# Attention written out for all 128 steps, with the partial sums copied in one piece

## The edit

All 128 steps are written out on TensorE, ScalarE and VectorE, and the steps of GpSimd too, so that no loop, no branch and no register stands in their waits; SyncE keeps its loops. ScalarE copies `o_ps` in one instruction over 113 partitions into one tile in place of two over 49. GpSimd first copies the upper half of that tile down to `half` and then adds it. VectorE forms a step's negated maxima right behind the step's last coarse tile, before the first one of the next step. The wait on the coarse banks reaches back three places throughout.

```diff
-        self.ot, self.quarter = [sb(f"ot{n}", [32 + self.ROWS, QB]) for n in range(2)], sb("quarter", [self.ROWS, QB])
+        self.ot, self.half, self.quarter = sb("ot", [3 * 32 + self.ROWS, QB]), sb("half", [32 + self.ROWS, QB]), sb("quarter", [self.ROWS, QB])
...
     def add_halves(self, eng, s):
 
+        upper = 32 + self.ROWS
         eng.wait_ge(self.ot_ready, s + 2)
-        eng.tensor_tensor(self.ot[0][:, :], self.ot[0][:, :], self.ot[1][:, :], ALU.add).then_inc(self.half_ready, 1)
+        eng.tensor_copy(self.half[:, :], self.ot[2 * 32:2 * 32 + upper, :]).then_inc(self.moved, 1)
+        eng.wait_ge(self.moved, s + 1)
+        eng.tensor_tensor(self.ot[0:upper, :], self.ot[0:upper, :], self.half[:, :], ALU.add).then_inc(self.half_ready, 1)
         eng.wait_ge(self.half_ready, s + 1)
 
     def add_quarters(self, eng, s):
 
-        eng.tensor_copy(self.quarter[:, :], self.ot[0][32:32 + self.ROWS, :]).then_inc(self.quarter_ready, 1)
+        eng.tensor_copy(self.quarter[:, :], self.ot[32:32 + self.ROWS, :]).then_inc(self.quarter_ready, 1)
         eng.wait_ge(self.quarter_ready, s + 1)
-        eng.tensor_tensor(self.total[:, :], self.ot[0][0:self.ROWS, :], self.quarter[:, :], ALU.add).then_inc(self.total_ready, 1)
+        eng.tensor_tensor(self.total[:, :], self.ot[0:self.ROWS, :], self.quarter[:, :], ALU.add).then_inc(self.total_ready, 1)
...
-        def steps(eng, body):
-
-            def two_heads(hp):
-                for b in range(2 * NQB):
-                    kp, block = divmod(b, NQB)
-                    first = hp if b == 0 and not isinstance(hp, int) else None
-                    body(hp, b, b % 2, kp, last_keys=(b - 1) // NQB % 2, unless_first=first, ends=NQB - block)
-
-            with eng.Fori(0, H // 2 - 1) as hp:
-                two_heads(hp)
-            two_heads(H // 2 - 1)
-
-        def index(eng, s):
-
-            return s if isinstance(s, int) else eng.snap(s)
+        def steps(body):
+
+            for s in range(STEPS):
+                head, block = divmod(s, NQB)
+                body(s, s % 2, head % 2, head // 2, NQB - block)
...
                 def load_v(n, head):
                     pool.tensor_copy(vh[n][:, :, 0:DK], v_all[:, head, :, :]).then_inc(v_ready, 1)
+                    pool.wait_ge(v_ready, head + 1)
...
-                with pool.Fori(0, H // 2 - 1) as hp:
-                    for n in range(2):
-                        with pool.Fori(1, NQB + 1) as i:
-                            combine((2 * hp + n) * NQB + i)
-
-                        load_v(n, 2 * hp + n + 2)
-                with pool.Fori((H - 2) * NQB + 1, STEPS - 1) as s:
+                for s in range(1, STEPS - 1):
                     combine(s)
+                    head, block = divmod(s, NQB)
+                    if block == 0 and head + 1 < H:
+                        load_v((head + 1) % 2, head + 1)
...
-                def wait_for_bank(t, n, idx, place):
+                def wait_for_bank(t, n, idx):
 
                     if idx == 0:
-                        pe.wait_ge(mq_loaded[n], MQ_DMAS * ((t - n) // 2 + 1) if isinstance(t, int) else MQ_DMAS // 2 * (t - n) + MQ_DMAS)
-                    behind = COARSE if place >= PLACES % COARSE else PLACES % COARSE
-                    pe.wait_ge(tops_ready, UNITS * t + idx - behind + 1)
+                        pe.wait_ge(mq_loaded[n], MQ_DMAS * ((t - n) // 2 + 1))
+                    pe.wait_ge(tops_ready, UNITS * t + idx - COARSE + 1)
...
-                        if g == 0:
-                            before(lambda: times_v(s - 1, last_keys, NG - 1))
-                        else:
+                        if g > 0:
                             times_v(s, kp, g - 1)
-
-                steps(pe, body)
+                        elif s > 0:
+                            times_v(s - 1, (s - 1) // NQB % 2, NG - 1)
+
+                steps(body)
                 times_v(STEPS - 1, 1, NG - 1)
...
-                    for half in range(2):
-                        last = act.activation(sums.ot[half][:, :], o_ps[2 * 32 * half:2 * 32 * half + 32 + sums.ROWS, :], ACT.Copy)
-                    last.then_inc(sums.ot_ready, 1)
+                    act.activation(sums.ot[:, :], o_ps[0:3 * 32 + sums.ROWS, :], ACT.Copy).then_inc(sums.ot_ready, 1)
...
-                            if g == 0 and e == SUMS_AFTER:
-                                if unless_first is None:
-                                    take_sums(s - 1)
-                                else:
-                                    with act.If(unless_first):
-                                        take_sums(s - 1)
-
-                steps(act, body)
+                            if g == 0 and e == SUMS_AFTER and s > 0:
+                                take_sums(s - 1)
...
-                def body(hp, b, half, kp, last_keys, unless_first, ends):
-                    s = index(dve, hp * 2 * NQB + b)
-
-                    def bank(idx, t):
-                        return coarse[(UNITS * b + idx - AHEAD + UNITS * t) % COARSE][:, :]
-
-                    if within(s + 1):
-                        for idx in range(AHEAD, UNITS):
-                            reduce_max(s + 1, 1 - half, idx, bank(idx, 0))
-                    if within(s + 2):
-                        reduce_max(s + 2, half, 0, bank(0, 1))
+                def reduce(t, idx):
+                    if within(t):
+                        reduce_max(t, t % 2, idx, coarse[(UNITS * t + idx) % COARSE][:, :])
+
+                def body(s, half, kp, hp, ends):
+                    for idx in range(AHEAD, UNITS):
+                        reduce(s + 1, idx)
                     if within(s + 1):
                         max_rows(s + 1, 1 - half)
-                    if within(s + 2):
-                        for idx in range(1, INVERT_AFTER + 1):
-                            reduce_max(s + 2, half, idx, bank(idx, 1))
-                    if unless_first is None:
+                    for idx in range(0, INVERT_AFTER + 1):
+                        reduce(s + 2, idx)
+                    if s > 0:
                         sums.invert(dve, s - 1)
-                    else:
-                        with dve.If(unless_first):
-                            sums.invert(dve, s - 1)
-                    if within(s + 2):
-                        for idx in range(INVERT_AFTER + 1, AHEAD):
-                            reduce_max(s + 2, half, idx, bank(idx, 1))
-
-                steps(dve, body)
+                    for idx in range(INVERT_AFTER + 1, AHEAD):
+                        reduce(s + 2, idx)
+
+                steps(body)
```

More of the change, by code:

```diff
@@ L943, in __init__ @@
         self.inverses = inverses
-        self.ot_ready, self.half_ready, self.quarter_ready, self.total_ready = sem("ot_ready"), sem("half_ready"), sem("quarter_ready"), sem("total_ready")
+        self.ot_ready, self.moved, self.half_ready, self.quarter_ready, self.total_ready = sem("ot_ready"), sem("ot_moved"), sem("half_ready"), sem("quarter_ready"), sem("total_ready")
         self.few_loaded, self.inv_ready, self.inv_saved = sem("few_loaded"), sem("inv_ready"), sem("inv_saved")
@@ L1038, in attention_phase @@
         P_LEAD, V_LEAD = UNITS + AHEAD, RING // GROUP
-        PLACES = 2 * NQB * UNITS
         C_DMAS, K_DMAS, KB_DMAS, Q_DMAS, MQ_DMAS, M_DMAS = 16 * 2, 16 * 4, 16 * 2, 16 * 10, 16 * 6, 16 * 2 * QT
-        def steps(eng, body):
-            def two_heads(hp):
-                for b in range(2 * NQB):
-                    kp, block = divmod(b, NQB)
-                    first = hp if b == 0 and not isinstance(hp, int) else None
-                    body(hp, b, b % 2, kp, last_keys=(b - 1) // NQB % 2, unless_first=first, ends=NQB - block)
-            with eng.Fori(0, H // 2 - 1) as hp:
-                two_heads(hp)
-            two_heads(H // 2 - 1)
-        def index(eng, s):
-            return s if isinstance(s, int) else eng.snap(s)
+        def steps(body):
+            for s in range(STEPS):
+                head, block = divmod(s, NQB)
+                body(s, s % 2, head % 2, head // 2, NQB - block)
         def within(s):
@@ L1245, in _ @@
                 pe.wait_ge(tops_ready, UNITS + AHEAD)
-                def body(hp, b, half, kp, last_keys, unless_first, ends):
-                    s = index(pe, hp * 2 * NQB + b)
-                    def before(work):
-                        if unless_first is None:
-                            work()
-                        else:
-                            with pe.If(unless_first):
-                                work()
-                    pe.wait_ge(q_loaded[half], Q_DMAS * (hp * NQB + b // 2 + 1))
+                def body(s, half, kp, hp, ends):
+                    pe.wait_ge(q_loaded[half], Q_DMAS * (s // 2 + 1))
                     pe.wait_ge(v_ready, 2 * hp + kp + 1)
@@ L1269, in body @@
                                 if tile is None and within(t):
```

(8 more changed lines are left out.)

## What the kernel has to compute

```python
ctx = X @ We.T
influence = jnp.einsum('bqe,bke->bqk', ctx, ctx)
Q, K, V = (heads(Wq), heads(Wk), heads(Wv))
scores = jnp.einsum('bhqd,bhkd->bhqk', Q, K) * SCALE + 0.1 * influence[:, None]
attn = jax.nn.softmax(scores, axis=-1)
out = jnp.einsum('bhqk,bhkd->bhqd', attn, V)
out = out.transpose(0, 2, 1, 3).reshape(b, s, d) @ Wo.T
...
x = x + 0.5 * _L0_ffn_ref(_layernorm(x, axis=-1), w_gate, w_up, w_down)
x = x + _L0_attn_ref(_layernorm(x, axis=-1), Wq, Wk, Wv, Wo, We)
x = x + 0.5 * _L0_ffn_ref(_layernorm(x, axis=-1), w_gate, w_up, w_down)
```

## Where the time went without the edit

| what | us |
|---|---|
| median of 3 runs | 3857.72 (3854.74 to 3858.94) |
| profiled execution | 3857.52, span 3855.7 |
| TensorE matmul busy | 3703.1 (96%) |
| VectorE busy | 3115.2 (81%) |
| ScalarE busy | 2644.6 (69%) |
| GpSimd busy | 1026.1 (27%) |

### Its profile

The page is one execution under the profiler, slowest core; times in us unless marked ns, Lnnn a source line. Parts: engine busy times, 40 slices in busy tenths (PEclk is TensorE's granted clock), DMA queues, the critical chain, the costliest instruction groups (busy, mean ns, idle before and its releaser), DMA issues. The chain is left out here.

```text
span 3855.7 us, 94552 instructions
## 1 busy us (share of the span) xinstructions
PE 3703.1 (96%) x28132; PEld 2143.2 (56%) x28132; DVE 3115.2 (81%) x5240; ACT 2644.6 (69%) x4945; POOL 1026.1 (27%) x779
## 2 busy tenths in 40 slices
PE   3998799999999999999999999999999999999699
PEld 2997455555555555555555555555555555555598
DVE  7996688878887888788878887888888888885698
ACT  4664377777777777777777777777777777777475
POOL 4990111111111111111111111111111111111597
PEclk9999799999999999999999999999999999999899
DMA  3004511212121212121212121212121212122000
GB/s 129 18 19 170 113 40 40 48 40 48 40 48 35 48 40 48 38 48 40 48 40 48 40 48 41 47 40 47 40 46 41 48 40 45 41 48 83 33 21 22
DMA packets 310669, 188.85 MB, mean 49 GB/s; under 512 B 197440, under 2 KB 240864, under 8 KB 309216
## 3 DMA queue, kind: packets, MB, share of 16 engines
q1 hardware_dynamic: 304688, 179.88, 21.0%
q10 hardware_dynamic: 5552, 3.44, 0.4%
HBM read 144.54 MB, written 33.55 MB: 46 GB/s over the span
## 5 line engine op out<-in xcount | busy, mean ns | idle before, releaser
L1338 DVE TENSOR_REDUCE tops<-coarse 128x1 f32<-128x512 f32 x4069 | 2509.3, 683 | 573.7 <-PE coarse L1206 573.1
L1323 ACT ACTIVATE x_all<-fine 128x512 f32<-128x512 f32 x4096 | 2092.5, 610 | 753.3 <-PE fine L1221 750.1
L1221 PE MATMUL fine<-query_a,key_a 64*128 64x512 f32 x4096 | 1569.3, 418 | 0.1
L1206 PE MATMUL coarse<-key_a,max_query 64*128 64x512 f32 x4069 | 1499.5, 428 | 38.6 <-issue 16.4
L1221 PE MATMUL fine<-query_c,key_c 64*128 64x512 f32 x4096 | 1522.1, 411 | 0.7 <-ACT x_all L1323 0.3
L1221 PE MATMUL fine<-query_b,key_b 33*128 33x512 f32 x4096 | 1466.9, 398 | 0.0
L1206 PEld LDWEIGHTS coarse<-key_a,max_query 64*128 64x128 f32 x4069 | 718.8, 186 | 631.6 <-ACT x_all L1323 339.2
L1230 PE MATMUL o_ps<-x_all,vh 128*32 128x512 f32 x8192 | 984.7, 598 | 0.0
L1221 PEld LDWEIGHTS fine<-query_a,key_a 64*128 64x128 f32 x4096 | 750.4, 185 | 203.7 <-DVE tops L1338 75.2
L971 POOL TENSOR_TENSOR ot<-ot 49x512 f32<-49x512 f32 x127 | 162.4, 1279 | 2454.9 <-ACT ot L1298 2454.9
L1221 PEld LDWEIGHTS fine<-query_b,key_b 33*128 33x128 f32 x4096 | 758.3, 185 | 99.0 <-DVE tops L1338 60.7
(11 more groups left out here) (191 smaller groups left out, 2600.3 us busy)
## 6 DMA issues: line engine op xcount, KB each, us to landing
query_c<-scratch_c_query SPq DMA_DIRECT2D x256, 128.0 KB, 2.7
query_a<-scratch_q_hi SPq DMA_DIRECT2D x512, 32.0 KB, 1.9
query_a<-scratch_c_query SPq DMA_DIRECT2D x256, 64.0 KB, 2.0
query_b<-neg_max SPq DMA_DIRECT2D x1024, 0.5 KB, 2.0
max_query<-scratch_q_hi SPq DMA_DIRECT2D x508, 32.0 KB, 1.8
max_query<-scratch_c_query SPq DMA_DIRECT2D x254, 64.0 KB, 2.0
query_b<-scratch_q_lo SPq DMA_DIRECT2D x256, 32.0 KB, 2.4
x_all<-in_L_attn_X SPq DMA_DIRECT2D x4, 1024.0 KB, 12.4
```

The source lines that it names most:

```text
L1206: return pe.matmul(bank, max_query[n][half_rows(r, 0, HALF), q * P:(q + 1) * P], key_a[keys][half_rows(r, 0, HALF), kb * 512:(kb + 1) * 51 ...
L1221: return pe.matmul(fine[i % 2][:, r, :], keys[rows, cols], query[rows, :], start=chunk == 0, stop=chunk == CHUNKS - 1)
L1323: act.activation(probs[:, i % RING, r, :], fine[i % 2][:, r, :], ACT.Exp).then_inc(probs_ready, 1)
L1338: dve.tensor_reduce(tops[n][:, idx // KB, idx % KB:idx % KB + 1], bank, AX.X, ALU.max).then_inc(tops_ready, 1)
```

## Timing with the edit

Faster: a run takes 1.0% less time than it did.

The kernel after the change takes 3819.77 us (median of 4 runs, 3816.35 to 3824.80) against 3858.33 us before: a ratio of 0.9900, interval 0.9883 to 0.9917, or 38.6 us less. The time lies in the forecast range, but the gain is more than twice the 17 us that the sum gave.

A forecast was written before the change was run, and what follows sets the result against it. The prediction took TensorE to set attention's pace, busy 349.99 of 350 us between jumps. Jumps (-22 us), one copy (-17) and constant waits (+22) gave about -17 us, near 3841 us, with 3815 to 3865 for 8 in 10.

The forecast's parts named there:

- the forecast range: Time of the whole kernel after the change: 3815 to 3865 us, for 8 in 10.
- the sum: Whole kernel: -22 us for jumps, -17 for one copy, +22 for constant waits, together about -17 us.
- the single copy: ScalarE's copy in attention: one for two saves 0.11 to 0.17 us in 127 steps, about 17 us.
- The half: One copy saves half or somewhat more of the pair's 0.22 us hold-up of TensorE: 0.11 to 0.17 us.
- The yardstick: Looped step: two groups around ScalarE's copies take 12.20 us, the other two 11.98, so copies delay TensorE about 0.22 us.
- The earlier maxima: VectorE's maxima formed sooner in attention: off TensorE's path, with no term in the forecast time.
- The jumps and their price: TensorE's six loop jumps in attention: about 4 us each by drained pipeline and lower clock, about 22 us gained.
- what takes it back: Constant waits in written-out attention steps: 24.38 against 24.18 us looped, 112 steps at 0.2 us lose about 22 us.
- GpSimd's extra move: GpSimd's added copy in attention: off TensorE's path, as GpSimd is busy 63 of 350 us; no term.

## Review

### Why the prediction was right in direction and wrong in size

**The main cause is the single copy, and the prediction gave it half its worth.** One copy in place of two took the kernel from 3857.80 to 3830.88 us where all steps are written out and the maxima stand in their old place, and from 3848.37 to 3819.77 us where the maxima stand sooner; together with GpSimd's steps written out it took the looped kernel from 3857.51 to 3826.91 us. That is 27 to 31 us each time, of 38.6 us in all. The prediction reckoned 17 us: it compared the two groups of a looped step that lie around the copies, 12.20 us, with the other two, 11.98 us, and took half of the difference or somewhat more. Both steps of that failed.

The half was wrong, since a hold-up isn't shared out by length. ScalarE's timeline of the kernel before, around the copies (first fence), and of the looped kernel with one copy (second):

```profile
1673.56 1.20 ACT L1298 ACTIVATE ot<-o_ps 49x512 f32<-49x512 f32 x2 [1.00 <-PE o_ps L1230]
1674.79 4.03 ACT L1323 ACTIVATE x_all<-fine 128x512 f32<-128x512 f32 x8
1680.67 4.13 ACT L1323 ACTIVATE x_all<-fine 128x512 f32<-128x512 f32 x8 [1.86 <-PE fine L1221]
1686.71 4.10 ACT L1323 ACTIVATE x_all<-fine 128x512 f32<-128x512 f32 x8 [1.91 <-PE fine L1221]
```

```profile
1660.69 0.60 ACT L1298 ACTIVATE ot<-o_ps 113x512 f32<-113x512 f32 x1 [0.98 <-PE o_ps L1231]
1661.57 4.09 ACT L1322 ACTIVATE x_all<-fine 128x512 f32<-128x512 f32 x8 [0.27 <-PE fine L1222]
```

Before, the exponentials begin 1.23 us after the copies, with no idle time: their tiles had been lying ready. With one copy of 0.60 us they begin 0.88 us after it, and ScalarE waits 0.27 us for TensorE first. So 0.88 us of copying are free, the pair overhangs by about 0.35 us, and the single copy by nothing. Of the 0.35 us the group behind wins 0.07 back (it takes 5.88 us where an undisturbed one takes 5.95), and 0.28 remain. TensorE shows where it paid, in the kernel before, at the seventh and eighth pair of a group's products, just behind the copies of another step; one row of weight loads and products of each pair:

```profile
1650.85 0.39 PE L1221 MATMUL fine<-query_b,key_b 33*128 33x512 f32 x1
1651.24 0.18 PEld L1221 LDWEIGHTS fine<-query_c,key_c 64*128 64x128 f32 x1 [0.43 <-ACT x_all L1323]
```

The load waits for ScalarE's exponential, and a pair that else follows in 0.23 us follows in 0.39. The single copy took 0.28 us off a looped step, from 24.19 to 23.91 us, and 0.22 off a written-out one, from 24.37 to 24.15.

The yardstick was not clean either. The "other two groups" held the maxima, and so a hold-up of their own. From 1674.79 us on the groups of the looped step before take 5.88, 6.04 and 5.94 us, and the one with the copies takes 6.32. The first wins time back from the copies and the second holds the maxima; the undisturbed one is the third, and four of 5.95 make 23.8 us. Held against two of those, the two groups around the copies stand 0.30 us over in place of 0.22. The looped kernel with one copy and the maxima sooner runs at 23.82 us a step. The trace of before held that floor, 0.37 us below the step, and the prediction didn't read it.

**The earlier maxima were said to lie off the path, and don't.** The prediction put them at nothing and gave no number for it; its one row there was GpSimd's. VectorE is busy 81% of the span, but it works in bursts of eight reductions back to back, and a burst is what TensorE's three coarse banks wait on. VectorE's timeline before (first fence) and after (second):

```profile
1655.99 0.69 DVE L1338 TENSOR_REDUCE tops<-coarse 128x1 f32<-128x512 f32 x1 [1.22 <-PE coarse L1206]
1656.60 0.18 DVE L1348 TENSOR_REDUCE neg_max<-tops 128x4 fp32r<-128x32 f32 x1
1656.69 4.27 DVE L1338 TENSOR_REDUCE tops<-coarse 128x1 f32<-128x512 f32 x7
```

```profile
1657.98 4.88 DVE L1310 TENSOR_REDUCE tops<-coarse 128x1 f32<-128x512 f32 x8 [1.13 <-PE coarse L1196]
1662.89 0.19 DVE L1320 TENSOR_REDUCE neg_max<-tops 128x4 fp32r<-128x32 f32 x1
1663.99 4.88 DVE L1310 TENSOR_REDUCE tops<-coarse 128x1 f32<-128x512 f32 x8 [0.91 <-PE coarse L1196]
```

Before, the 0.18 us stood behind the first reduction of a burst, and seven more came later for it. TensorE's weight loads of the kernel before show what that cost, at the same place of the group with the maxima (first row) and of the next group, which has none:

```profile
1658.02 0.18 PEld L1221 LDWEIGHTS fine<-query_a,key_a 64*128 64x128 f32 x1 [0.29 <-DVE tops L1338]
1663.98 0.18 PEld L1221 LDWEIGHTS fine<-query_a,key_a 64*128 64x128 f32 x1 [0.19 <-DVE tops L1338]
```

After, the maxima fall into the pause between two bursts, while TensorE multiplies by V. This took 0.08 to 0.09 us off a step: 9.4 us (3857.80 to 3848.37, written out, two copies), 11.1 us (3830.88 to 3819.77, written out, one copy) and 11.3 us (3826.91 to 3815.60, loops, one copy).

**The jumps and their price were right, and so was what takes it back.** The prediction set 22 us for six jumps against 22 us for 112 steps at the pace of the last 16 steps of before, which were written out already. Its own row of a stretch with a jump, 34 matmuls short at 2784 in 350 us, gives 4.3 us a jump and 26 us for six; in the trace the six steps with a jump hold 23.7 us more than six others. With all steps written out and nothing else changed a step takes 24.37 us, as the last 16 did, and the kernel 3857.80 us, a ratio of 1.0005 (0.9996 to 1.0015). With one copy the looped kernel took 3826.91 us and the written-out one 3830.88, with the maxima sooner as well 3815.60 and 3819.77; the intervals of neither pair part the two. So the part of the change with the most lines is not shown to have brought anything.

The Trainium skill, in "Runtime: NRT & Kernel Launch", section "Instruction fetch mechanics", says that instructions are fetched ahead in order only, that a branch to what isn't loaded stalls, and that this is one reason why kernels prefer full unrolling where possible. A stall at the jumps agrees with this trace, where each of the six steps with a jump is 2.8 to 4.6 us longer than the others; the preference doesn't, by the ratio of 1.0005. That fetching is what the jumps wait for, no run here shows.

**GpSimd's extra move costs nothing, as forecast.** GpSimd first moves the upper half of the sums down, 610 ns a step, on an engine that is busy 29% of the span; TensorE's waits after name nothing of GpSimd within attention's steps.

The two mis-sized terms account for the miss: 27 to 31 us for the copy in place of 17, and 9 to 11 for the maxima in place of none, beside jumps and written-out pace that nearly cancel, as forecast.

### What to carry to other kernels

Where an engine is shown busy throughout, find a group of a repeating step that nothing holds up, and hold the others against it: four times 5.95 us told what the step could lose, while a comparison with disturbed groups fell short. The shortest group isn't always that one: the 5.88 us here were a group that won time back from the one before. A delay on an engine with slack costs only its overhang beyond the moment when its next input is ready, so halving it can remove the whole cost, as it did here; and an engine that works in bursts has its slack between them, so a small piece of work belongs in the pause. Price a written-out loop on both sides, the jumps that go and the pace of the straight code, and look in the kernel for a tail that already has that form.

### What the runs showed of the hardware

TensorE's straight-line code with constant waits runs its steps 0.25 us slower than the loop with waits on registers when TensorE alone is written out, with one copy (24.16 against 23.91 us), and 0.18 us slower with two copies and all engines written out (24.37 against 24.19). The trace shows where: at one place of each group. TensorE's timeline of the kernel with loops, one copy and the maxima sooner (first fence) and of the kernel after, which differs from it by the written-out steps (second), at the product that in the second waits for a coarse bank and for an exponential at once, and at the next pair:

```profile
1668.54 0.42 PE L1222 MATMUL fine<-query_a,key_a 64*128 64x512 f32 x1
...
1668.80 0.39 PE L1222 MATMUL fine<-query_c,key_c 64*128 64x512 f32 x1
```

```profile
1666.02 0.47 PE L1210 MATMUL fine<-query_a,key_a 64*128 64x512 f32 x1
...
1666.33 0.39 PE L1210 MATMUL fine<-query_c,key_c 64*128 64x512 f32 x1
```

The next pair follows after 0.26 us with loops and after 0.31 written out; as medians of the 49 or 50 groups between 1640 and 1940 us these are 0.26 and 0.31 too, and four times 0.05 is most of the 0.24 us between the two kernels' steps. In the loop, in all 50 groups of that stretch, the wait for the exponential stands on a register instruction, 0.34 us ahead of the product's load. In the written-out form the load carries that wait itself, and the wait for the bank stands on a semaphore instruction of 51 ns that starts 0.08 us ahead of it (medians of the traces). That this is why is argued only: no run moved the waits in the written-out form.

A ScalarE copy of 512 columns takes 599 ns from 113 partitions and 593 ns from 49. The Trainium skill, in "ScalarE: Activation LUTs", section "What ACT_TABLE_LOAD costs", gives 186 ns and 0.833 ns a column with immediate scale and bias, from which an estimate for 512 columns is 612 ns; the trace agrees within 4%.
